# Attention scores as three 64-row passes on two halves of the TensorE array, with the probability-value chunks of a head pair grouped

### Which function is being tuned?

```python
for i in range(L):                      # L = 4, H = 16, DH = 64
    qkv = h @ W_qkv[i]
    q, k, val = jnp.split(qkv, 3, axis=-1)
    kr = (r @ W_r[i]).reshape(s_len, H, DH)
    AC = jnp.einsum('bqhd,bkhd->bhqk', q + u, k)
    BD = jnp.einsum('bqhd,khd->bhqk', q + v, kr)
    prob = jax.nn.softmax((AC + BD) * inv_sqrt_d, axis=-1)
    vec = jnp.einsum('bhqk,bkhd->bqhd', prob, val).reshape(b, s_len, H * DH)
    h = layer_norm(h + vec @ W_o[i], ln1_g[i], ln1_b[i])
    ff = jax.nn.relu(h @ W_ff1[i] + b_ff1[i]) @ W_ff2[i] + b_ff2[i]
    h = layer_norm(ff, ln2_g[i], ln2_b[i])
```

### Which lines change?

The rounded parts and the rests of queries and keys get buffers of their own, with one head of the pair on partitions 0 to 63 and the other on 64 to 127; nothing is doubled or moved to the other half any more. A query tile of both heads is scored together: three passes per head (rounded x rounded, rounded x rest, rest x rounded), each with 64 rows of the array, the heads taking turns instruction by instruction and writing two PSUM banks. The tiles of a pair are thus ordered by query block with the heads alternating. Scores are issued every second step, two tiles at once and four ahead; six probability buffers replace four. The four probability-value chunks of the previous pair are issued together in step 4, right behind that step's scores and before its transposes. The splits of query and key become one instruction each on all 128 partitions, the query's rest is computed one step earlier, and the copies of ScalarE serve one head, those of VectorE the other.

```diff
@@ -331,14 +331,15 @@
         vu_pad = sb("vu_pad", [P, H])
         kr_feat = sb("kr_feat", [P, HP, S])
 
-        N_PROB = 4
-        AHEAD = 3
+        N_PROB = 6
+        AHEAD = 4
         x_hi = sb("x_hi", [P, S], F32R)
         x_lo = sb("x_lo", [P, S], F32R)
-        q_st = sb("q_st", [P, 2, 2, S], F32R)
+        q_hi = sb("q_hi", [P, 2, S], F32R)
+        q_lo = sb("q_lo", [P, 2, S], F32R)
         k_sum = sb("k_sum", [P, S])
-        k_hi = sb("k_hi", [P, 2, 2, S], F32R)
-        k_lo = sb("k_lo", [P, 2, 2, S], F32R)
+        k_hi = sb("k_hi", [P, 2, S], F32R)
+        k_lo = sb("k_lo", [P, 2, S], F32R)
         v_tok = sb("v_tok", [P, T, HP // 2 * P])
         neg_max = sb("neg_max", [P, N_PROB])
         sums = sb("sums", [P, 2, 2 * T])
@@ -376,7 +377,7 @@
         s_krc = (sem("kr_act"), sem("kr_dve"))
         s_xhi, s_xlo = sem("x_hi"), sem("x_lo")
         s_q, s_qhi, s_qlo = sem("q"), sem("q_hi"), sem("q_lo")
-        s_k, s_ksum, s_khi, s_kdup, s_klo = sem("k"), sem("k_sum"), sem("k_hi"), sem("k_dup"), sem("k_lo")
+        s_k, s_ksum, s_khi, s_klo = sem("k"), sem("k_sum"), sem("k_hi"), sem("k_lo")
         s_v, s_vc = sem("v"), sem("vc")
         s_S, s_max, s_exp = sem("scores"), sem("max"), sem("exp")
         s_T, s_ca, s_cv = sem("probT"), sem("copied_act"), sem("copied_dve")
@@ -509,24 +510,15 @@
             def _(pool):
                 prev = pool.alloc_register("prev_pool")
                 pool.reg_mov(prev, B)
-                klo_turns = Turns(pool, s_klo, 4, 4)
                 rec_turns, r_turns, hn_turns = Turns(pool, s_rec), Turns(pool, s_r), Turns(pool, s_hn)
                 pool.memset(attn[:], 0.0).then_inc(s_cv, 1)
                 pool.sem_inc(s_res, 1)
 
                 def k_low(it, p):
 
-                    pool.wait_ge(s_khi, (it * HP + p + 1) * 2)
-                    for i in range(4):
-                        a, r, to = i // 2, halves[i // 2], halves[(i + 1) // 2 % 2]
-                        if i >= 1:
-
-
-                            pool.wait_ge(s_klo, (it * HP + p) * 4 + i)
-                        pool.tensor_tensor(k_lo[to, p % 2, a, :], k_sum[r, :],
-                                           k_hi[r, p % 2, a, :].bitcast(F32), ALU.subtract)\
-                            .then_inc(s_klo, 1)
-                    klo_turns.wait()
+                    pool.wait_ge(s_khi, it * HP + p + 1)
+                    pool.tensor_tensor(k_lo[:, p % 2, :], k_sum[:], k_hi[:, p % 2, :].bitcast(F32),
+                                       ALU.subtract).then_inc(s_klo, 1)
 
                 def widen():
                     rec_turns.wait()
@@ -589,16 +581,8 @@
 
                 def q_high(it, p):
                     act.wait_ge(s_q, it * HP + p + 1)
-                    for a, r in enumerate(halves):
-                        act.activation(q_st[r, p % 2, a, :], psA[r, :], ACT.Identity,
-                                       bias=u_col[r, p:p + 1]).then_inc(s_qhi, 1)
-
-                def k_double(it, p):
-
-                    for a, r in enumerate(halves):
-                        act.wait_ge(s_khi, (it * HP + p) * 2 + a + 1)
-                        act.activation(k_hi[halves[1 - a], p % 2, a, :], k_hi[r, p % 2, a, :].bitcast(F32),
-                                       ACT.Copy).then_inc(s_kdup, 1)
+                    act.activation(q_hi[:, p % 2, :], psA[:], ACT.Identity, bias=u_col[:, p:p + 1])\
+                        .then_inc(s_qhi, 1)
 
                 def v_out(it, n, ps):
                     act.wait_ge(s_v, it * 2 * T + n + 1)
@@ -611,15 +595,16 @@
 
                 def exponential(it, j):
                     act.wait_ge(s_max, it * NT + j + 1)
-                    w = j // 8
+                    w, t, a = j // 8, j % 8 // 2, j % 2
+                    i = a * T + t
                     act.activation(prob[:, j % N_PROB, :], prob[:, j % N_PROB, :], ACT.Exp, scale=-1.0,
                                    bias=neg_max[:, j % N_PROB:j % N_PROB + 1],
-                                   accum_out=sums[:, w % 2, j % 8:j % 8 + 1]).then_inc(s_exp, 1)
+                                   accum_out=sums[:, w % 2, i:i + 1]).then_inc(s_exp, 1)
 
                 def copy_even(it, j):
-                    w, a, t = j // 8, j % 8 // T, j % T
+                    w, t = j // 8, j % 8 // 2
                     act.wait_ge(s_T, it * NT + j + 1)
-                    act.activation(prob_t[:, w % 2, a, :, t * P:(t + 1) * P],
+                    act.activation(prob_t[:, w % 2, 0, :, t * P:(t + 1) * P],
                                    psT[0].rearrange("p (c q) -> p c q", c=T), ACT.Copy).then_inc(s_ca, 1)
 
                 def z_out(it):
@@ -670,8 +654,6 @@
                                 exponential(it, j + AHEAD)
                             if s == 1 and w + 1 < HP:
                                 q_high(it, w + 1)
-                            if s == 2 and w + 1 < HP:
-                                k_double(it, w + 1)
                             if s == 4 and w >= 1:
                                 r_out(it, w)
                             if (w, s) == (2, 4):
@@ -714,35 +696,31 @@
                 dve.sem_inc(s_attn, 1)
 
                 def q_low(it, p):
-                    for a, r in enumerate(halves):
-                        dve.wait_ge(s_qhi, (it * HP + p) * 2 + a + 1)
-                        dve.scalar_tensor_tensor(out=q_st[halves[1 - a], p % 2, a, :], in0=psA[r, :],
-                                                 scalar=u_col[r, p:p + 1],
-                                                 in1=q_st[r, p % 2, a, :].bitcast(F32),
-                                                 op0=ALU.add, op1=ALU.subtract).then_inc(s_qlo, 1)
+                    dve.wait_ge(s_qhi, it * HP + p + 1)
+                    dve.scalar_tensor_tensor(out=q_lo[:, p % 2, :], in0=psA[:], scalar=u_col[:, p:p + 1],
+                                             in1=q_hi[:, p % 2, :].bitcast(F32), op0=ALU.add,
+                                             op1=ALU.subtract).then_inc(s_qlo, 1)
 
                 def k_high(it, p):
                     dve.wait_ge(s_k, it * HP + p + 1)
                     if p >= 1:
-                        dve.wait_ge(s_klo, (it * HP + p) * 4)
+                        dve.wait_ge(s_klo, it * HP + p)
                     dve.tensor_tensor(k_sum[:], psB[:], kr_feat[:, p, :], ALU.add).then_inc(s_ksum, 1)
                     dve.wait_ge(s_ksum, it * HP + p + 1)
-                    for a, r in enumerate(halves):
-                        dve.tensor_copy(k_hi[r, p % 2, a, :], k_sum[r, :]).then_inc(s_khi, 1)
+                    dve.tensor_copy(k_hi[:, p % 2, :], k_sum[:]).then_inc(s_khi, 1)
 
                 def least(it, j):
 
-                    w, a = j // 8, j % 8 // T
-
+                    w, a = j // 8, j % 2
                     score_turns.wait()
                     dve.tensor_tensor_reduce(prob[:, j % N_PROB, :], psS[j % 3][:],
                                              kr_bias[:, 2 * w + a, :], -SCALE, 3e38, ALU.add, ALU.min,
                                              neg_max[:, j % N_PROB:j % N_PROB + 1]).then_inc(s_max, 1)
 
                 def copy_odd(it, j):
-                    w, a, t = j // 8, j % 8 // T, j % T
+                    w, t = j // 8, j % 8 // 2
                     dve.wait_ge(s_T, it * NT + j + 1)
-                    dve.tensor_copy(prob_t[:, w % 2, a, :, t * P:(t + 1) * P],
+                    dve.tensor_copy(prob_t[:, w % 2, 1, :, t * P:(t + 1) * P],
                                     psT[1].rearrange("p (c q) -> p c q", c=T)).then_inc(s_cv, 1)
 
                 def reciprocals(it, p):
@@ -818,7 +796,7 @@
                                 copy_odd(it, j)
                             if s == 1 and w + 1 < HP:
                                 k_high(it, w + 1)
-                            if s == 3 and w + 1 < HP:
+                            if s == 2 and w + 1 < HP:
                                 q_low(it, w + 1)
                             if (w, s) == (0, 6):
                                 add_residual(it, dve.snap(prev, min_val=0, max_val=B))
@@ -909,18 +887,21 @@
                     t, c = slice(n % T * P, (n % T + 1) * P), slice(n // T * 4 * P, (n // T + 1) * 4 * P)
                     three_pass(pe, ps[:], x_hi[:, t], x_lo[:, t], vw_hi[:, c], vw_lo[:, c]).then_inc(s_v, 1)
 
-                def scores(it, j):
-                    w, a, t = j // 8, j % 8 // T, j % T
-                    if j % T == 0:
-                        pe.wait_ge(s_qlo, (it * HP + w) * 2 + a + 1)
-                        pe.wait_ge(s_kdup, (it * HP + w) * 2 + a + 1)
-                        pe.wait_ge(s_klo, (it * HP + w) * 4 + 2 * a + 2)
-                    if j >= 3:
-                        pe.wait_ge(s_max, it * NT + j - 2)
-                    q = q_st[:, w % 2, a, t * P:(t + 1) * P]
-                    pe.matmul(psS[j % 3][:], q, k_hi[:, w % 2, a, :], start=True, stop=False)
```

(44 more changed lines are left out.)

### What does the profiler show before the change?

One profiled execution on the slowest core, in us unless ns is written; L12 is line 12 of the kernel. 1 busy time (PEld: TensorE's weight loads), 2 busy tenths in 40 slices (PEclk: granted clock), 3 DMA queues, 4 the chain that ended last, 5 costly groups with the idle time before them and its releaser, 6 DMA issues. The chain is left out here.

```text
span 2551.5 us, 45701 instructions
## 1 busy us (share of the span) xinstructions
PE 2445.7 (96%) x13516; PEld 1632.6 (64%) x13516; DVE 1759.7 (69%) x4418; ACT 1780.5 (70%) x3701; POOL 930.3 (36%) x806
## 2 busy tenths in 40 slices
PE   7999999999999999999999999999999999987998
PEld 3656566665666666665666666656666666656997
DVE  7767777676767676777767676767767777774224
ACT  5767777777868676777768687767767686843452
POOL 5434343433434343434344344434343433422000
PEclk8999999999999999999999999999999999997999
DMA  2000000001000000010000000000000000030000
GB/s 78 14 11 1 2 1 1 2 9 35 5 12 1 2 1 2 1 34 10 9 7 1 2 1 2 1 35 9 9 7 1 2 1 2 1 92 2 1 0 17
DMA packets 36409, 27.44 MB, mean 11 GB/s; under 512 B 10744, under 2 KB 32640, under 8 KB 35584
## 3 DMA queue, kind: packets, MB, share of 16 engines
q1 hardware_dynamic: 36096, 23.64, 3.2%
HBM read 22.59 MB, written 1.05 MB: 9 GB/s over the span
## 5 line engine op out<-in xcount | busy, mean ns | idle before, releaser
L738 DVE CUSTOM_DVE_ANT_0 prob<-bank,kr_bias 128x512 f32<-128x512 f32 x1024 | 695.8, 685 | 435.0 <-PE bank L922 424.2
L615 ACT ACTIVATE prob<-prob,neg_max 128x512 f32<-128x512 f32 x1024 | 737.3, 720 | 248.8 <-DVE neg_max L738 231.0
L526 POOL TENSOR_TENSOR k_lo<-k_sum,k_hi 64x512 fp32r<-64x512 f32 x512 | 653.7, 1277 | 516.3 <-DVE k_hi L731 486.1
L930 PE MATMUL bank<-ident,prob 128*128 128x128 f32 x4096 | 615.3, 273 | 1.8
L930 PEld LDWEIGHTS bank<-ident,prob 128*128 128x128 f32 x4096 | 502.1, 139 | 154.1 <-issue 20.7
L947 PE MATMUL bank<-prob_t,v_tok 128*64 128x512 f32 x2064 | 557.3, 622 | 3.2 <-issue 3.1
L921 PE MATMUL bank<-k_hi,q_st 128*128 128x512 f32 x1024 | 483.7, 472 | 0.0
L622 ACT ACTIVATE prob_t<-bank 128x512 f32<-128x512 f32 x512 | 301.6, 589 | 151.9 <-PE bank L930 149.2
L922 PE MATMUL bank<-k_lo,q_st 128*128 128x512 f32 x1024 | 402.5, 393 | 0.0
L745 DVE COPY prob_t<-bank 128x512 f32<-128x512 f32 x512 | 351.5, 686 | 37.3 <-PE bank L930 37.3
L921 PEld LDWEIGHTS bank<-k_hi,q_st 128*128 128x128 f32 x1024 | 192.9, 188 | 251.7 <-DVE neg_max L738 123.8
(11 more groups left out here) (173 smaller groups left out, 2905.5 us busy)
## 6 DMA issues: line engine op xcount, KB each, us to landing
prob_t<-in_L_attn_W_qkv SPq DMA_DIRECT2D x4, 1024.0 KB, 5.5
o_w<-in_L_attn_W_o SPq DMA_DIRECT2D x5, 512.0 KB, 3.8
f_w<-in_L_attn_W_ff SPq DMA_DIRECT2D x10, 256.0 KB, 2.7
kr_feat<-in_L_attn_W_r SPq DMA_DIRECT2D x4, 512.0 KB, 3.3
prob_t<-in_L_attn_W_qkv SPq DMA_DIRECT2D x4, 512.0 KB, 6.6
kr_bias<-in_L_ffn_W SPq DMA_DIRECT2D x1, 2048.0 KB, 8.7
kr_bias<-in_L_ffn_W SPq DMA_DIRECT2D x4, 512.0 KB, 9.7
h_tok<-in_L_attn_x SPq DMA_DIRECT2D x4, 256.0 KB, 4.0
```

What stands on the lines that cost most here:

```text
L526: pool.tensor_tensor(k_lo[to, p % 2, a, :], k_sum[r, :], k_hi[r, p % 2, a, :].bitcast(F32), ALU.subtract)\
L615: act.activation(prob[:, j % N_PROB, :], prob[:, j % N_PROB, :], ACT.Exp, scale=-1.0, bias=neg_max[:, j % N_PROB:j % N_PROB + 1], accum_ou ...
L738: dve.tensor_tensor_reduce(prob[:, j % N_PROB, :], psS[j % 3][:], kr_bias[:, 2 * w + a, :], -SCALE, 3e38, ALU.add, ALU.min, neg_max[:, j % ...
L930: mm = pe.transpose(psT[j % 2][:, n * P:(n + 1) * P], prob[:, j % N_PROB, n * P:(n + 1) * P], ident[:])
```

### How fast was the old version?

| quantity | value |
|---|---|
| median of 3 runs | 2559.95 us (2559.62 to 2565.41) |
| span of the profiled execution | 2551.5 us |
| TensorE matmul busy | 2445.7 us (96%) |
| VectorE busy | 1759.7 us (69%) |
| ScalarE busy | 1780.5 us (70%) |
| GpSimd busy | 930.3 us (36%) |
| scores, L921 and L922 | 483.7 and 402.5 us, x1024 each |
| probability-value chunks, L947 | 557.3 us, x2064 |
| key rest on GpSimd, L526 | 653.7 us, x512, 1277 ns each |
| key doubling on ScalarE, L600 | 161.1 us, x256, 629 ns each |
| query split, L593 (ScalarE) and L719 (VectorE) | 172.9 and 191.9 us, x256 each |

### Faster or slower?

The kernel now needs 4.0% more time.

| | before | changed |
|---|---|---|
| median | 2559.78 us | 2661.23 us (2658.65 to 2667.49) |
| ratio to before, 95% interval | 1 | 1.0395 [1.0379, 1.0411] |
| span of the profiled execution | 2551.5 us | 2659.7 us |
| TensorE, VectorE, ScalarE, GpSimd busy | 2445.7, 1759.7, 1780.5, 930.3 us | 2395.9, 1586.8, 1493.4, 440.1 us |
| mean granted TensorE clock, of full speed | 0.979 | 0.971 |

A forecast was written before the change was run, and what follows sets the result against it. TensorE, busy for 96% of the span, was taken to bound the attention loop. Chunks -123, scores +36 and new waits +67 us summed to -20 us, giving 2540 us, range 2445 to 2635.

The forecast's parts named there:

- The wait term: After the grouped chunks VectorE, starved, catches up late for the next pair's scores: 0.6 us x 112, 67 us lost.
- the chunk term: Four probability-value chunks issued together on TensorE take 3.6 us, not 4.7: 1.1 us saved per regrouped pair, 123 us.
- The score term: Score visits on TensorE: three side-by-side passes plus split entry and exit, 1.15 against 1.08 us, 36 us lost.
- Off the path: The ScalarE duplicates and halved splits that go away were said not to affect the time; no term in the sum.

### Why was the prediction wrong?

The forecast was 2540 us, 20 us faster, as the sum of three terms; measured was 2661 us, 101 us slower. The runs give a sum of four (the chunks are the probability-value chunks, the burst is four of them issued together; the rests are what rounding leaves of queries and keys; pairs 0 to 7 are the head pairs of one iteration):

| term | forecast | measured | by what |
|---|---|---|---|
| four chunks in one visit instead of four visits | -123 | -57 | that alone, on the kernel before: 2502.6 us |
| three split passes instead of four full ones | +36 | +49 | scores as four full-array passes, with the chunks moved ahead of step 4's scores: 2577.3 to 2528.0 us |
| TensorE waits for the next pair's rests | +67 | +84 | the chunks moved ahead of step 4's scores: 2661.2 to 2577.3 us |
| score pairs wait for banks at an iteration's head | none | +25 | third score pair behind the first transposes: 2661.2 to 2636.5 us |
| sum | -20 | +101 | |

That the sum closes this well is partly luck. The first three rows are steps of one chain of kernels, 2559.8, 2502.6, then 2528.0, 2577.3 and 2661.2 us, and leave 25 us between 2502.6 and 2528.0. By the timelines these lie at the head of an iteration, which takes 12.95 us in the one kernel and 14.54 in the other, times 16. The fourth row comes from another run, and it and the score row both hold falls of the clock at the head. The wait for the rests was measured in two ways that agree, 84 us each as differences and 81 and 89 us by the ratios to the kernel before.

**The main cause of the measured outcome** is the wait for the rests. The next pair's first scores stand in step 4, ahead of the burst of chunks, and ask for the rests of its keys and queries, which GpSimd and VectorE finish after TensorE has run out of other work (954.29 us against 953.50 us in one pair, where TensorE then starts at 954.53 us). In total that is 83.8 us of idle TensorE. With scores that read only the rounded parts, and so wait for no rest, the kernel took 2577.6 us; with the burst issued ahead of those scores, so that it covers the wait, and with every instruction kept, 2577.3 us. In the kernel before, scores run three tiles ahead, so the next pair is first asked for a step later.

**The wait term was foreseen, and roughly in size** (0.6 us a pair, 67 us), but the reason given for it does not hold. The forecast had VectorE starving during the burst and catching up behind it. Yet the wait is 1.03 us on average in pair 1, although pair 0 has no burst: there VectorE began the key sum 1.34 us after the key projection was done (951.80 against 950.46 us), since two reductions and a copy stood ahead of it. With the burst moved ahead of step 4's scores VectorE still ran out of work for 2.61 us during a burst, and no wait for a rest was left. And grouping alone on the kernel before gained 57 us. What counts is that the scores stood on the wrong side of the burst.

**The step that failed is the chunk term: 1.1 us in each of 112 pairs.** The saving per visit was read nearly rightly: grouping alone made pairs 1, 3, 4 and 5 shorter by 0.85 to 1.03 us. But it was multiplied by all seven pairs. Pair 2 gained 0.02 us, since TensorE waits there for VectorE's copies (0.76 us ahead of one set of transposes), and pairs 6 and 7 with the handover to the next iteration took 32.1 us, against 31.4 before, where 2.2 us less was forecast. TensorE's idle time ahead of the next iteration's key projection grew from 36.1 to 53.1 us there. It is 49.7 us in the changed kernel and 37.2 us in the changed kernel with the chunks spread again, so it goes with the grouping; the profile names no releaser for most of it, and why it grows stays open. In the changed kernel, with the scores split, grouping is worth 48 us at best (2624.9 us with the chunks spread, 2577.3 us with the burst ahead of the scores), again less than half of 123.

**The head of an iteration was left out.** Before the first transposes there are now three score pairs in place of four tiles, and each of the later ones waits 0.9 us for a bank that VectorE has not reduced. The head grew from 12.6 to 15.6 us. In 10 of 16 iterations the granted clock also falls to its lower level there (0.54 from 1073.5 to 1077.0 us, near 1.2 of 2.4 GHz); in the kernel before, never at that place. Issuing the third score pair behind the first transposes gave 25 us back: 14.4 us less of bank waits, and no such fall in any iteration.

**The score term had the right sign; its size is open.** The halves do run side by side, three passes of both heads in 0.90 us. The entry costs 0.53 us from the transposes against 0.35 to 0.36 for full-array work, and the transposes that follow cost 0.41 us instead of 0.35, which the forecast did not count separately. The 49 us by which four full-array passes are faster hold more than that: 13.4 us less of bank waits, and 13 falls of the clock at the head that do not come any more, about 25 us by an estimate of 2 us each from the timelines. The two overlap, so the rest can't be told. The Trainium skill says in TensorEngine Tiling, Key Properties, that changing the tiling mode drains the engine, and that tiles work independently; this trace agrees with both, by the 0.53 us and the 0.90 us.

**Off the path, as foreseen:** ScalarE lost 287 us of busy time, VectorE 173 us and GpSimd 490 us. No run took that part alone, but no gain of it shows: the kernel that has it, with full-array scores and the burst ahead, took 2528.0 us, against 2502.6 us with the grouping alone.

### What carries over to other kernels?

When work is gathered into a burst on the engine that sets the pace, put the burst between the last input and the first consumer of whatever is nearly late: the same instructions in the other order cost 84 us here. A saving in each turn of a loop holds only in the turns where that engine is the limit to the end; look for the handover at the end of the loop before multiplying. Splitting the array to save one pass in four did not pay here, where every visit is a short one between full-array work: count the edges. And before a difference of two runs is put down to one cause, compare the granted clock in the same places of both.

### What did the hardware show that was not expected?

- Changing the array's split shows on both sides of a visit of about 0.9 us: 0.18 us more ahead of it (0.53 against 0.35) and 0.06 us more for the set of transposes behind it (0.41 against 0.35). All in all 1.84 us against 1.71 us for four full-array passes, one pass more than the three of the split.
- Gaps of 0.93 and 0.92 us at an iteration's head, with 0.96 us of work between them, were followed by a stretch at a granted clock of 0.54 (near 1.2 GHz) in 10 of 16 iterations of the changed kernel and in 13 of 16 with the burst moved ahead; in the other iterations the same gaps were not. With one such gap in a head (the third score pair issued later), or with two of half the length (four full-array passes, 0.46 us on average), it happened in none of 16. Single gaps of about 1 us in pairs 1 to 6 went by without a fall: the granted clock from 933.3 to 1032.7 us was 1.00. What decides between the iterations no run shows.
- GpSimd's subtraction of 512 columns took 1277 ns for 64 partitions before and 1277 ns for 128 partitions after: the other 64 partitions cost it nothing.
